# Attention B: the next group's weights one chunk per step, in pieces held twice by the group's parity

### What is the reference?

```python
w = (qw.astype(float32) - 8.0) * repeat(scales, 128, axis=0)   # for q, k, v and o
q, k, v = x @ w_q, x @ w_k, x @ w_v          # 512 -> 4096, 1024, 1024
q, k = rope(q), rope(k)
k, v = repeat(k, 4), repeat(v, 4)            # 8 groups, 4 query heads each
scores = where(causal, q @ k.T / sqrt(128), lowest)
ctx = softmax(scores) @ v
out = ctx @ w_o                              # 4096 -> 512
```

### What was edited?

The split weights, `wh`, `wl`, `woh` and `wol`, are held twice, by the parity of the group, and the float32 staging buffer shrinks to four slots of one chunk. In each step one chunk of the next group is loaded, one is dequantised, and this one is split by ScalarE and GpSimd; chunk `t + 1` is loaded in step `t`. The scales of q, k and v lie in one buffer in memory, so that a chunk of them takes one transfer instead of three. All eight chunks of group 0 are split ahead of its first step. The turned queries are held twice, by the parity of the step, and the turned keys of odd groups are stored in reverse order of the steps, in a buffer one tile longer. The engines' loops are cut at another step. The diff, cut to its core:

```diff
@@ -151,18 +155,18 @@
         with ExitStack() as mem:
             xTh, xTl = (scoped(mem, f"xT{c}", [P, KC, S], F16) for c in "hl")
-            qTh, qTl = (scoped(mem, f"qT{c}", [P, R, P], F16) for c in "hl")
-            kTh, kTl = (scoped(mem, f"kT{c}", [P, S], F16) for c in "hl")
+            qTh, qTl = (scoped(mem, f"qT{c}", [P, 2, R, P], F16) for c in "hl")
+            kTh, kTl = (scoped(mem, f"kT{c}", [P, S + P], F16) for c in "hl")
...
-            scoped(mem, "gap", [P, 3 * P * 2])
-            wh, wl = (scoped(mem, f"w{c}", [P, KC, BW], F16) for c in "hl")
-            woh, wol = (scoped(mem, f"wo{c}", [P, R, D], F16) for c in "hl")
-            st = scoped(mem, "st", [P, KC * BW + R * D])
+            scoped(mem, "gap", [P, P])
+            wh, wl = (scoped(mem, f"w{c}", [P, 2, KC, BW], F16) for c in "hl")
+            woh, wol = (scoped(mem, f"wo{c}", [P, 2, R, D], F16) for c in "hl")
+            st = scoped(mem, "st", [P, STAGES, BW])
@@ -216,19 +218,26 @@
             return t if t > 1 else t + T * par
+        def k_slot(t, par):
+
+            return T - t if par else t
+
@@ -342,13 +347,13 @@
         def steps(step, eng):
-            for g, t in [(0, t) for t in range(T)] + [(1, 0), (1, 1)]:
+            for t in range(T - 1):
+                step(0, t, 0)
+            with eng.Fori(0, G // 2 - 1) as gg:
+                for g, t in [(0, T - 1)] + [(1, t) for t in range(T)] + [(2, t) for t in range(T - 1)]:
+                    step(gg * 2 + g, t, g % 2)
+            for g, t in [(G - 2, T - 1)] + [(G - 1, t) for t in range(T)]:
                 step(g, t, g % 2)
-            with eng.Fori(0, G // 2 - 1) as gg:
-                for g, t in [(0, t) for t in range(2, T)] + [(1, t) for t in range(T)] + [(2, 0), (2, 1)]:
-                    step(gg * 2 + (g + 1), t, (g + 1) % 2)
-            for t in range(2, T):
-                step(G - 1, t, (G - 1) % 2)
         block = ctx.enter_context(nc.Block())
@@ -413,14 +416,14 @@
                 if c < KC:
-                    for c0, w, w_d, s_d in ((0, R * P, qq_d, sq_n), (R * P, P, qk_d, sk_n), (R * P + P, P, qv_d, sv_n)):
-                        sp.dma_start(stq[:, c, c0:c0 + w].bitcast(I32),
+                    for c0, w, w_d in ((0, R * P, qq_d), (R * P, P, qk_d), (R * P + P, P, qv_d)):
+                        sp.dma_start(st[:, c % STAGES, c0:c0 + w].bitcast(I32),
                                      w_d[c * P:(c + 1) * P, ds(g * w, w)]).then_inc(s_wl[c], 16)
-                        sp.dma_start(scale[:, c % 2, c0:c0 + w],
-                                     s_d[c:c + 1, ds(g * w, w)].rearrange("o n -> (o n)").partition_broadcast(P)).then_inc(s_wl[c], 16)
+                    sp.dma_start(scale[:, c % 2, :],
+                                 sp_n[c:c + 1, ds(g, 1), :].rearrange("o g n -> (o g n)").partition_broadcast(P)).then_inc(s_wl[c], 16)
                 else:
                     h = c - KC
-                    sp.dma_start(sto[:, h, :].bitcast(I32), qo_d[ds(g * (R * P) + h * P, P), :]).then_inc(s_wl[c], 16)
+                    sp.dma_start(st[:, c % STAGES, 0:D].bitcast(I32), qo_d[ds(g * (R * P) + h * P, P), :]).then_inc(s_wl[c], 16)
                     sp.dma_start(scale[:, c % 2, 0:D],
                                  so_n[ds(g * R + h, 1), :].rearrange("o n -> (o n)").partition_broadcast(P)).then_inc(s_wl[c], 16)
@@ -434,12 +437,16 @@
                                      x[HALF // 8 * (n % 2):HALF // 8 * (n % 2) + HALF // 8, 2 * b + f, :]
                                      ).then_inc(s_nat[b], 16)
-            for c in range(2, KC + R):
+            for c in range(2, CHUNKS):
                 sp.wait_ge(s_dq, c - 1)
+                if c >= STAGES:
+                    sp.wait_ge(s_wlp, c - STAGES + 1)
                 load_chunk(0, c)
                 if c in (3, 5, 7):
                     natural((c - 3) // 2)
             natural(3)
+            sp.wait_ge(s_wlp, CHUNKS - STAGES + 1)
+            load_chunk(1, 0)
             def hold(what, count):
@@ -451,15 +458,11 @@
             def step(g, t, par):
                 u = g * T + t
-                for c in LOADS.get(t, ()) if not (isinstance(g, int) and g == G - 1) else ():
-                    if c < 2:
-                        hold(s_wlp, g * KC + KC)
-                        hold(s_dq, g * 8 + 8)
-                    else:
-                        hold(s_dq, g * 8 + 8 + c - 1)
-                    if c == KC:
-                        hold(s_wld, g * R + R)
-                    load_chunk(g + 1, c)
+                g2, c = (g + 1, t + 1) if t < T - 1 else (g + 2, 0)
+                if not (isinstance(g2, int) and g2 >= G):
+                    hold(s_dq, g2 * CHUNKS + c - 1)
+                    hold(s_wlp, g2 * CHUNKS + c - STAGES + 1)
+                    load_chunk(g2, c)
                 for h in range(R):
                     hold(s_lo, u * R + h + 1)
                     if h == 0 and exists(*before(g, t, 2)):
...
-            def low_parts(g):
-
-                for c in range(KC):
-                    pool.wait_ge(s_wh, g * 8 + c + 1)
-                    pool.tensor_tensor(wl[:, c, :], stq[:, c, :], wh[:, c, :], ALU.subtract).then_inc(s_wlp, 1)
-
-            def output_low(g, c):
-                pool.wait_ge(s_wh, g * 8 + KC + c + 1)
-                pool.tensor_tensor(wol[:, c, :], sto[:, c, :], woh[:, c, :],
-                                   ALU.subtract).then_inc(s_wld, 1)
+            def low_part(g, c, par):
+                pool.wait_ge(s_wh, g * CHUNKS + c + 1)
+                if c < KC:
+                    pool.tensor_tensor(wl[:, par, c, :], st[:, c % STAGES, :], wh[:, par, c, :],
+                                       ALU.subtract).then_inc(s_wlp, 1)
+                else:
+                    pool.tensor_tensor(wol[:, par, c - KC, :], st[:, c % STAGES, 0:D], woh[:, par, c - KC, :],
+                                       ALU.subtract).then_inc(s_wlp, 1)
             def step(g, t, par):
                 last = isinstance(g, int) and g == G - 1
-                if t == 2:
-                    for c in range(R):
-                        output_low(g, c)
                 if not (last and t == T - 1):
                     rope_add(g * T + t + 1)
-                if t == T - 2 and not last:
-                    low_parts(g + 1)
-
-            low_parts(0)
+                if not last:
+                    low_part(g + 1, t, 1 - par)
+
+            for c in range(CHUNKS):
+                low_part(0, c, 0)
             rope_add(0)
@@ -605,13 +604,13 @@
             exps(G - 1, True)
             o_copy(2 * G - 1)
-            def high_parts(g, c):
-
-                act.wait_ge(s_dq, g * 8 + c + 1)
+            def high_part(g, c, par):
+
+                act.wait_ge(s_dq, g * CHUNKS + c + 1)
                 if c < KC:
-                    nc.scalar.activation(wh[:, c, :], stq[:, c, :], ACT.Copy).then_inc(s_wh, 1)
+                    nc.scalar.activation(wh[:, par, c, :], st[:, c % STAGES, :], ACT.Copy).then_inc(s_wh, 1)
                 else:
-                    nc.scalar.activation(woh[:, c - KC, :], sto[:, c - KC, :], ACT.Copy).then_inc(s_wh, 1)
+                    nc.scalar.activation(woh[:, par, c - KC, :], st[:, c % STAGES, 0:D], ACT.Copy).then_inc(s_wh, 1)
             def gate(q, p):
                 act.wait_ge(s_fd, q * (T // 2) + p + 1)
...
-            tokens(2, 0, 1, 2, 3)
+            tokens(2, 0, 1)
+            high_part(0, 4, 0)
+            high_part(0, 5, 0)
+            tokens(2, 2, 3)
             hidden_turned(0, 3)
+            high_part(0, 6, 0)
+            high_part(0, 7, 0)
             root(2, 1)
@@ -647,11 +651,12 @@
                 nc.scalar.activation(vh[:, v_slot(t, par), :], ps[:, 7, P:2 * P], ACT.Copy,
                                      scale=HEADROOM / (XSCALE * WSCALE)).then_inc(s_vb, 1)
-            def turned(v, t):
+            def turned(v, t, par):
                 act.wait_ge(s_qkT, v + 1)
-                nc.scalar.activation(qTh[:].rearrange("p h n -> p (h n)"), ps[:, 6, :], ACT.Copy,
+                nc.scalar.activation(qTh[:, t % 2].rearrange("p h n -> p (h n)"), ps[:, 6, :], ACT.Copy,
                                      scale=HEADROOM / (XSCALE * WSCALE)).then_inc(s_qke, 1)
-                nc.scalar.activation(kTh[:, t * P:(t + 1) * P], ps[:, 7, 0:P], ACT.Copy,
+                c = k_slot(t, par) * P
+                nc.scalar.activation(kTh[:, c:c + P], ps[:, 7, 0:P], ACT.Copy,
                                      scale=HEADROOM / (XSCALE * WSCALE)).then_inc(s_qke, 1)
             def context_high(g, t):
@@ -686,22 +691,16 @@
                     nc.scalar.activation(hl[:, h, 0:n], pr[:, h, 0:n], ACT.Copy,
                                          scale=rden[:, h:h + 1]).then_inc(s_hi, 1)
-                if t == 2:
-                    if exists(*before(g, t, 3)):
-                        act.wait_ge(s_op, g * T)
-                    for c in range(KC, KC + R):
```

(136 more changed lines are left out.)

2 lines of the change are left out of this document (removed).

### What does the profiler show before the change?

The page is one execution under the profiler, slowest core; times in us unless marked ns, Lnnn a source line. Parts: engine busy times, 40 slices in busy tenths (PEclk is TensorE's granted clock), DMA queues, the critical chain, the costliest instruction groups (busy, mean ns, idle before and its releaser), DMA issues.

```text
span 1660.3 us, 25620 instructions
## 1 busy us (share of the span) xinstructions
PE 1490.3 (90%) x7932; PEld 695.2 (42%) x7932; DVE 1247.7 (75%) x2583; ACT 872.4 (53%) x1468; POOL 243.0 (15%) x174
## 2 busy tenths in 40 slices
PE   5789999999998997989898998998898989989979
PEld 3313332323332454545444444444444444445534
DVE  4387888888884486887786886886786886877864
ACT  2106766667676234565464564564564565455631
POOL 2102000000000121222122122122022022122120
PEclk9859999999999997999999999999999999999989
DMA  3991000000001141673763763763863873863531
GB/s 111 144 168 72 1 1 0 0 0 0 0 0 18 53 127 26 143 149 71 159 138 65 174 125 63 172 132 65 167 134 61 173 140 73 166 121 58 98 71 51
DMA packets 361480, 144.93 MB, mean 87 GB/s; under 512 B 315704, under 2 KB 333624, under 8 KB 361344
## 3 DMA queue, kind: packets, MB, share of 16 engines
q1 hardware_dynamic: 361360, 143.48, 41.7%
HBM read 59.64 MB, written 6.19 MB: 40 GB/s over the span
## 4 chain that ended last, share of the span: by engine, by line
PE 45%; DVE 27%; DMA 8%; issue 8%; SPq 7%; ACT 4%; ACTq 0%; DVEq 0%; POOL 0%
PE ps L1227 9%; PE ps L1280 7%; DVE hl L1050 6%; PE ps L1266 6%; DVE nmr L1033 6%; DMA scale<-sv_n 4%; PE ps L1445 3%; PE ps L1447 3%; PE ps L1446 3%; SPq L467 3%; PE ps L1407 2%; DMA hlT<-hl 2%; SPq L419 2%; SPq L417 2%; DVE mx L835 2%
## 5 line engine op out<-in xcount | busy, mean ns | idle before, releaser
L678 ACT ACTIVATE x<-ps,nmb,factor 128x128 f32<-128x128 f32 (+7 forms) x256 | 211.9, 833 | 317.5 <-DVE nmb L1035 317.2
L835 DVE TENSOR_REDUCE mx<-ps 128x1 f32<-128x512 f32 x512 | 327.8, 686 | 66.6 <-PE ps L1227 64.4
L593 ACT ACTIVATE proj<-ps 128x1024 f32<-128x1024 f32 x256 | 248.5, 1021 | 121.9 <-PE ps L1266 121.0
L1050 DVE SCALAR_TENSOR_TENSOR hl<-x,rden,hl 128x128 f16<-128x128 f32 (+7 forms) x256 | 216.6, 846 | 22.0 <-ACT hl L686 17.4
L1227 PE MATMUL ps<-ks,qs 96*128 (+1 forms) x512 | 199.7, 413 | 30.6 <-DVE pieces L860 15.1
L686 ACT ACTIVATE hl<-x,rden 128x128 f16<-128x128 f32 (+7 forms) x256 | 184.2, 767 | 41.2 <-DVE rden L1046 39.6
L508 POOL TENSOR_TENSOR tmp<-tmp 128x640 f32<-128x640 f32 x64 | 98.5, 1539 | 713.4 <-DVE tmp L1029 713.4
L1445 PE MATMUL ps<-kTh,qTh 128*128 128x512 f16 (+3 forms) x384 | 126.7, 330 | 75.1 <-ACT x L678 43.5
L1033 DVE TENSOR_REDUCE nmr<-ps 128x1 f32<-128x128 f32 (+7 forms) x256 | 191.8, 749 | 0.0
L1445 PE MATMUL ps<-wh,xTh 128*128 128x256 f16 (+1 forms) x512 | 168.3, 329 | 0.0
L1446 PE MATMUL ps<-wl,xTh 128*128 128x256 f16 (+1 forms) x512 | 168.1, 328 | 0.0
(11 more groups left out here) (155 smaller groups left out, 2215.2 us busy)
## 6 DMA issues: line engine op xcount, KB each, us to landing
st<-in_L_attn_b_qw_q_dram SPq DMA_DIRECT2D x32, 256.0 KB, 3.4
scale<-sq_n SPq DMA_DIRECT2D x32, 256.0 KB, 3.6
st<-in_L_attn_b_qw_o_dram SPq DMA_DIRECT2D x32, 256.0 KB, 3.4
scale<-so_n SPq DMA_DIRECT2D x32, 256.0 KB, 4.1
qs<-scratch SPq DMA_DIRECT2D x24, 256.0 KB, 8.3
hlT<-hl SPq DMA_TRANSPOSE x256, 3.7
scratch<-pieces SPq DMA_DIRECT2D x5, 768.0 KB, 13.2
xnat<-attn_a_hidden_state_dram SPq DMA_DIRECT2D x8, 256.0 KB, 5.6
```

What stands on the lines that cost most here:

```text
L593: nc.scalar.activation(pbuf[:, e % 4, :].rearrange("p (b n) -> p b n", b=2), ps[:, b:b + 2, :], ACT.Exp, scale=float(HD) ** -0.5).then_inc ...
L678: nc.scalar.activation(pr[:, h, 0:n], flat(2 * (h % 2), n), ACT.Exp, bias=nmb[:, h:h + 1], scale=factor[:, par, 0:1], accum_out=den[:, h:h ...
L835: nc.vector.tensor_reduce(mx[:, f, k // 2, k % 2:k % 2 + 1], ps[:, bank(k), :], AX.X, ALU.max).then_inc(s_mx, 1)
L1050: nc.vector.scalar_tensor_tensor(hl[:, h, n:2 * n], pr[:, h, 0:n], rden[:, h:h + 1], hl[:, h, 0:n], ALU.mult, ALU.subtract).then_inc(s_lo, 1)
```

### How fast was the old version?

| | before |
| --- | --- |
| median of 3 runs | 1665.17 us (1660.73 to 1668.76) |
| profiled execution: time, span | 1662.07 us, 1660.3 us |
| mean granted TensorE clock | 0.966 of full speed |
| PE, DVE, ACT, POOL busy | 90%, 75%, 53%, 15% |
| chain that ended last | PE 45%, DVE 27%, DMA 8%, issue 8%, SP's queue 7%, ACT 4% |

### What was expected?

The prediction took VectorE to pace attention B's large steps, with TensorE the limit once it is relieved. Gains of 65 us less 20 us of costs gave 45, of which 25 were counted: 1640 us, between 1618 and 1662.

### Faster or slower?

The kernel now needs 3.2% less time.

| | before | after |
| --- | --- | --- |
| median | 1665.95 us (1660.73 to 1668.76, 4 runs) | 1611.26 us (1609.94 to 1621.11, 4 runs) |
| ratio | | 0.9683, 95% interval 0.9642 to 0.9724 |
| profiled execution: time, span | 1662.07, 1660.3 us | 1621.11, 1619.3 us |
| mean granted TensorE clock | 0.966 | 0.963 |
| PE, DVE, ACT, POOL busy | 90%, 75%, 53%, 15% | 91%, 77%, 54%, 15% |

The change takes 54.7 us away; 25 were forecast. The profiled execution is the slowest of the four after the change: the others took 1609.94 to 1611.51 us at a clock of 0.969 to 0.973. So the traces show 41 of the 54.7 us.

What follows compares the result with a forecast made beforehand.

Steps and rivals of the forecast that it cites:

- The waits for the loads: Attention B's large steps: VectorE's waits for transfers of weights and scales vanish with chunks issued a whole step ahead, 19 us.
- Half of VectorE's dequantisation moved out of the large steps: Steps 4 to 7: only four narrow chunks of eight stay, freeing 3.8 us a group, 27 us for seven groups.
- Four of ScalarE's copies out of step 6: Step 6, ahead of the softmax scaling: one narrow copy stays, about 2.7 us less, 19 us for seven groups.
- the double pieces: Weights and keys: their two copies were claimed to take no time of their own.
- The discount: Whole sum: a little over half counted, 25 us, since TensorE, some 10% idle, becomes the limit once VectorE is relieved.
- a sum of 45 us: Whole kernel: gains of 65 us less 20 us of added costs.
- the 65 that the terms asked for: Large steps of attention B: waits for transfers, dequantisation and ScalarE's copies removed, together 65 us.
- The costs (20 us): Steps 1 to 3 and the start: 18 us for ScalarE's copy, some 2 us for splitting all eight chunks first.
- ScalarE's copy ahead of the turned queries in steps 1 to 3: Steps 1 to 3: a 0.84 us copy delays the eviction that the next step's keys wait for, 18 us.
- Step 0, which I took as free: Steps 0 to 3: VectorE's dequantisation falls into its waits for TensorE; no cost charged.
- The longer start: Before the first step: all eight chunks must be split instead of four, some 2 us.
- The way to a slower kernel: Groups' ends: loads collide with transposes, waits of 10.8 us double, large steps gain nothing; 1694 us; slower by over 0.5%: 0.10.

### Why was the prediction wrong, and where it was right?

**What made the kernel faster.** The next group's weights held the four large steps of each group (the last four of eight in attention B) above TensorE's own time, in three ways at once: waits for their loads, VectorE's dequantisation, and the copies that split them. The change takes all three away. Steps are numbered from 0. In steps 4 to 6 a group takes 42.1 us instead of 49.9, and step 7 takes 16.84 instead of 17.93 us outside the turns of the loop: 8.9 us a group, 62 us in seven groups. After the change TensorE is busy 14.07 of 14.07, 15.16 of 15.16 and 16.83 of 16.83 us in steps 5, 6 and 7, and dequantising only 32 columns of each chunk of weights in the changed kernel, which leaves the rest as it was loaded, made it no faster (1618.14 us), while the same cut in the kernel before gave 25.1 us.

**The waits for the loads, taken as gone (19 us): right.** In the kernel before, twelve transfers of two chunks were issued in a row and waited for one step later. Issuing them one step earlier, with four buffers for the scales instead of two and no other change, took 20.5 us away, in steps 4 and 5 alone (1645.81 us).

**Half of VectorE's dequantisation moved out of the large steps (27 us): right in kind, not measured by itself.** Cut to 32 columns of each chunk in the kernel before, the dequantisation gave 1.0 us each in steps 6 and 7, exactly the time taken off its instructions, and 0.8 and 0.6 us of 1.5 in steps 4 and 5, where the loads were still waited for. The whole cut gave 25.1 us, but it took 5.1 us a group from VectorE where the change moves 3.8, so that its nearness to 27 is in part luck.

**Four of ScalarE's copies out of step 6 (19 us): right only together with the double pieces.** Cut to 32 columns in the kernel before, they gave 2.26 us of step 6, 16 us in seven groups, but 1.44 us a group came back in step 7, where TensorE's matmuls then waited 9.5 us in all for GpSimd's low parts of the new weights; the kernel took 1657.26 us, 7 less. Moved behind the softmax scaling they gave nothing at all (1670.42 us): VectorE's wait for the turned queries, which then come later, grew from 5.7 to 19.5 us, and TensorE waited 13.4 us for the low parts. I had put down the double pieces (the split weights held twice) as taking no time, and had not seen that they give some: with the weights held once, ScalarE's copies, GpSimd's four low parts (7.3 us in a row in the kernel before, 8.1 with the copies cut, in one group) and the projection must follow each other within steps 6 and 7. No run had the double pieces and nothing else, so their share alone is not measured.

**The discount: the step that failed.** From a sum of 45 us I counted on a little over half, 25 us, since TensorE, with some 10% idle, "becomes the limit once VectorE is relieved". It does become the limit, but only where the gain has been taken in full. The room was there to be read: in the kernel before, the last group, which loads nothing, ran its steps 4 to 6 in 12.79, 13.92 and 15.20 us against 15.40, 16.50 and 18.02 in the mean of the others. That is 8.0 us a group, 56 us, of which the traces show 54.7 come (and 7.6 in step 7, 62.3 in all). The 10% of idle TensorE that I took for a narrow margin are some 90 us of attention B's 900, more than the 65 that the terms asked for. With the sum left whole, 1665 - 45 is 1620 us, 9 from the measured median of 1611.

**The costs (20 us): right in sum by luck, wrong in place.** I charged 18 us to ScalarE's copy ahead of the turned queries in steps 1 to 3, and left out that four narrow copies (0.61 us each) leave step 2. These steps together cost 7.3 us in seven groups (1.5, 3.9 and 1.9), the turns of the old loop in step 2 left out. Step 0, which I took as free because VectorE's dequantisation would fall into its waits for TensorE, grew from 12.01 to 13.30 us, 9.0 us. There VectorE still has the two largest low parts of step 7 to do, and the dequantisation now comes between them and the rotation; TensorE then waits for the exponential behind, which it did not in this place before. Cut to 32 columns in the changed kernel, the dequantisation gave 0.42 us of the 1.29 back. VectorE's timeline and one line of TensorE's in step 0 of group 3, after the change:

```profile
980.15 1.28 DVE L1049 SCALAR_TENSOR_TENSOR hl<-x,rden,hl 128x1024 f16<-128x1024 f32 x1
...
981.34 0.95 DVE L951 SCALAR_TENSOR_TENSOR st<-st,scale 128x768 f32<-128x768 int32 x1
...
982.21 0.81 DVE L1014 TENSOR_TENSOR tmp<-ps,cosines 128x640 f32<-128x640 f32 x1
...
984.90 0.23 PE L1444 MATMUL ps<-kTh,qTh 128*128 128x128 f16 x1 [1.01 <-ACT x L683]
```

The remaining cost is the turn of the loop, which I had not looked at: 5.5 us in two turns before (14.74 and 13.88 us against 11.57), 10.3 after (21.94 and 22.03 against 16.84). The longer start, put at 2 us, is 1.35 us in these two executions: the first `qTl` starts at 637.25 instead of 635.90 us. That is within what executions differ by: it starts at 634.25 us with the loads moved and at 637.81 us with the copies moved, which leave the start as it was, and at 635.61 us in the changed kernel with its dequantisation cut.

**The sum of the traces.** Steps 4 to 6 give 54.7 us and step 7 gives 7.6; step 0 takes 9.0, steps 1 to 3 7.3, the turns 4.8 more than before and the start 1.35, 22.5 together. That leaves 39.8 of the 41.0 us between the two spans; the last group gives 0.3 more. The medians differ by 13.7 us more than the traces, and this part has no place in the steps: the profiled execution of the changed kernel, 1621.11 us, was the longest of its four, at a granted clock of 0.963 against 0.969 to 0.973, and that of the kernel before was 4 us under its median. By the traces the sum of 45 us was 4 too high; by the medians it was 10 too low. The forecast of 25 was too low by both.

**The way to a slower kernel, loads in every step that collide with the transposes of the probabilities: it did not come.** TensorE's waits for these transposes were 6.3 us after against 10.8 before, and 11.7 us in the changed kernel with its dequantisation cut, which has the same loads; no run shows them doubled.

### What carries over to other kernels?

Where one turn of a loop lacks the work that a change moves, its steps in the trace of the kernel before are the floor; take the room from them instead of discounting a sum by the mean busy share. An engine that works one for one on the chain (here two instructions shortened by 0.5 us each, and a step shortened by 1.0) can give what it has down to that floor. Buffers held twice are worth what they let stand elsewhere: here the earlier loads and the new order of the work, with single pieces and still two chunks in each large step, gave 7 us where the whole change gave 54.7. A limit behind the one removed (GpSimd between ScalarE's copies and the projection) cost 1.55 us a group in step 7, and the work of two chunks stayed in the steps. Idle times of a weight load and of the matmul behind it can be one and the same wait: before adding two lines, look at the timeline.

### What did the runs show of the hardware?

The turn of the engines' loop costs time on the chain, and it cost more where the change cuts the loop. At the turn after the change, VectorE's first instruction of step 7 stands behind a wait for nothing that the profile shows:

```profile
961.63 1.15 DVE L1049 SCALAR_TENSOR_TENSOR hl<-x,rden,hl 128x896 f16<-128x896 f32 x1 [5.34 <-issue]
```

The step grew by 5.1 and 5.2 us, against 3.2 and 2.3 us in the kernel before, where the cut lay in step 2. The Trainium skill, "Runtime: NRT & Kernel Launch", section "Instruction fetch mechanics", says that a taken branch to a place outside the pages held breaks the sequential prefetch and makes the engine fetch before it goes on; the trace agrees in that VectorE's wait stands at the two turns and nowhere else in attention B, and no run here shows whether the fetch is its cause. No run cut the changed kernel's loop elsewhere.

The turns aside, step 1 is the least steady one in every kernel (14.64 to 18.38 us in groups 1 to 6 after the change, 12.90 in group 0). At the end of step 0 of group 3 TensorE waited 1.0 us for the exponential, 0.7 for the low part of the values and 0.97 us for the transposes. Then the granted clock fell from 1.00 to half, the 1.2 GHz level, and its matmuls of 512 columns went from 0.38 to 0.63 us for some 3 us. The windows around it, and the matmuls:

```profile
988.20:991.70 3.50, 3.50 (x10) 1.24 (x9) 1.75 (x6) 0.53 (x3) 0.71 (x1) 0.51 0.62 179
991.70:1000.00 8.30, 8.30 (x50) 4.71 (x49) 3.58 (x8) 1.83 (x5) 0.00 (x0) 1.00 0.08 16
```

```profile
987.70 0.38 PE L1525 MATMUL ps<-hlT,vh 128*128 128x512 f16 x1 [0.97 <-DMA hlT<-hl]
...
988.44 0.63 PE L1525 MATMUL ps<-hlT,vh 128*128 128x512 f16 x1
...
991.97 0.38 PE L1525 MATMUL ps<-hlT,vh 128*128 128x512 f16 x1
```
